# Expert results read from PSUM by VectorE in one operation, with another order of routing and closing

## The edit

VectorE now adds the bias while it reads the product from PSUM; ScalarE's copy is gone, and the PSUM tile is free when VectorE's addition is done. `assign` follows `take_offsets` at once, ahead of the statistics of the first convolution; the counting product stands ahead of that convolution's last column. In the steady turns a chunk's `close_last` moves from the middle of turn t to the first part of turn t+1. The last segment is routed at the end of turn 18 and scattered there, where it was routed at the start of turn 19; chunk 13 closes in turn 19 and not in turn 20.

```diff
     # plan(): when a chunk closes, when the last segment is scattered
-                if c < len(chunks) and c in gathered_at and gathered_at[c] < (t, pos):
+                if c < len(chunks) and c in gathered_at and gathered_at[c] < (t, pos) and (pos or t > NG + 3):
                     closes[t, pos] = c
+                    finishes[(t, pos) if t > NG + 3 else (t + 1, 0)] = c
...
-                    while room > 1 and seg_scatter < len(segs) and (segs[seg_scatter].routed, 1 if t < NG + 3 else 0) <= (t, gap):
+                    while room > 1 and seg_scatter < len(segs) and (segs[seg_scatter].routed - (segs[seg_scatter].routed == NG + 3),
+                                                                    3 if segs[seg_scatter].routed == NG + 3 else 1) <= (t, gap):
...
     # what frees a PSUM tile with a result
-                            place("step", k, expert_result_copied, o_ + 1)
+                            place("step", k, expert_result_ready, o_ + 1)
...
     # sync: the stream of a chunk is loaded behind place 5, and the chunk stored there a turn later
-                for k in (0, 1, 2):
+                for k in (0, 1, 2, 3, 4):
                     expert_rows(t, k)
-                if (t, 1) in CLOSE and (t, 0) not in CLOSE:
-                    load_stream(CLOSE[t, 1])
-                for k in (3, 4, 5):
-                    expert_rows(t, k)
+                if (t, 0) in FINISH:
+                    store_chunk(FINISH[t, 0])
+                expert_rows(t, 5)
                 if on(t + 1):
                     load_x(t + 1)
+                if (t, 1) in CLOSE:
+                    load_stream(CLOSE[t, 1])
...
     # vector
             def bias_results(t, k):
-                for q in RESULTS_AT.get(places(t, k), ()):
-                    dve.wait_ge(expert_result_copied, q + 1)
-                    o = o_tiles[q % ORING]
-                    dve.tensor_tensor(o[:, :, :], o[:, :, :], experts[WHICH[q]][:, :, 192:256], ALU.add).then_inc(expert_result_ready, 1)
+                for step in STEPS_AT.get(places(t, k), ()):
+                    hidden, turned_, q = STEPS[step]
+                    if q is None:
+                        continue
+                    if turned_ is not None:
+                        dve.wait_ge(turned_tile_copied, turned_ + 1)
+                    if hidden is not None:
+                        dve.wait_ge(hidden_ready, hidden + 1)
+                    dve.wait_ge(expert_product_done, q + 1)
+                    wait(dve, expert_result_stored[q % ORING], stored(q % ORING, q - ORING) if q >= ORING else 0)
+                    product = PLACE["step", step][:, 0, 256:512].rearrange("p (n f) -> p n f", n=4)
+                    dve.tensor_tensor(o_tiles[q % ORING][:, :, :], product, experts[WHICH[q]][:, :, 192:256], ALU.add).then_inc(expert_result_ready, 1)
...
-                for s in routed_at(t, True):      # start of the turn
-                    choose(s)
-                    take_offsets(s)
-                    assign(s)
...
                 if (t, 0) in CLOSE:
                     close_first(CLOSE[t, 0])
+                if (t, 0) in FINISH:
+                    close_last(FINISH[t, 0])
                 if on(t - 3):
                     residual(t - 3)
                 bias_results(t, 3)
                 for s in routed_at(t, False):
                     take_offsets(s)
+                    assign(s)
                 if on(t):
                     norm_stats(1, t, relu_done[1], 3 * t + 3)
                 bias_results(t, 4)
...
-                for s in routed_at(t, False):
-                    assign(s)
-                if (t, 0) in CLOSE:
-                    close_last(CLOSE[t, 0])
                 bias_results(t, 5)
...
+                bias_results(t, 7)
                 if on(t + 1):
                     norm_shift(0, t + 1)
-                bias_results(t, 7)
                 if on(t - 2):
                     spread_exponents(t - 2)
                 bias_results(t, 8)
-                if (t, 1) in CLOSE and on(t):
-                    close_last(CLOSE[t, 1])
+                for s in routed_at(t, True):
+                    choose(s)
...
                 bias_results(t, 10)
+                for s in routed_at(t, True):
+                    take_offsets(s)
+                    assign(s)
...
     # scalar, evict()
-                    if result is not None:
-                        wait(act, expert_result_stored[result % ORING], stored(result % ORING, result - ORING) if result >= ORING else 0)
-                        act.activation(o_tiles[result % ORING][:, :, :].rearrange("p n f -> p (n f)"), tile[:, 0, 256:512], ACT.Copy).then_inc(expert_result_copied, 1)
...
     # tensor
-                for s in routed_at(t, True):      # start of the turn
-                    count(s)
...
                 expert_steps(t, 4)
+                for s in routed_at(t, False):
+                    count(s)
                 if on(t):
                     conv(1, t, 2)
-                for s in routed_at(t, False):
-                    count(s)
...
                 expert_steps(t, 10)
+                for s in routed_at(t, True):
+                    count(s)
```

More of the change, by code:

```diff
@@ L57, in plan @@
     steps, at_place, step_place, out_place, open_from = [], {}, {}, {}, {}
-    moves, closes, gathered_at, closed_at = {}, {}, {}, {}
+    moves, closes, finishes, gathered_at, closed_at = {}, {}, {}, {}, {}
     scatter_left = {s.no: s.width for s in segs}
@@ L165, in plan @@
     places = (at_place, moved, act_weights, results)
-    return segs, chunks, seg_of_slot, steps, places, moves, closes, (which, before, shared), buffer, open_from, t
+    return segs, chunks, seg_of_slot, steps, places, moves, (closes, finishes), (which, before, shared), buffer, open_from, t
 WRING, MORE = 4, 8
@@ L277, in build @@
         QR = 4 * 128
-        SEGS, CHUNKS, SEG_OF, STEPS, AT, MOVES, CLOSE, (WHICH, BEFORE, SHARED), BUFFER, OPEN_FROM, TURNS = plan(SIZES, NG)
+        SEGS, CHUNKS, SEG_OF, STEPS, AT, MOVES, (CLOSE, FINISH), (WHICH, BEFORE, SHARED), BUFFER, OPEN_FROM, TURNS = plan(SIZES, NG)
         STEPS_AT, MOVED_AT, ACT_WEIGHTS_AT, RESULTS_AT = AT
@@ L373, in build @@
         expert_product_done = sem("expert_product_done")
-        expert_result_copied = sem("expert_result_copied")
         expert_result_ready = sem("expert_result_ready")
@@ L436, in gains @@
             return table[k][:, :].rearrange("p (w j) -> p w j", w=w).unsqueeze(2).to_broadcast([128, w, GB, J])
-        SEQ = (("ct_late",), ("c10", 0, relu_done[1], 3, 1), ("m0",), ("turned", 2, turned_result_copied, 1, 1),
+        SEQ = (("c10", 0, relu_done[1], 3, 1), ("m0",), ("turned", 2, turned_result_copied, 1, 1),
                ("hacc0", 3, attention_out_ready, 2, 1), ("m1",), ("hacc1", 3, attention_out_ready, 2, 2), ("m2",),
                ("tok", 2, tokens_ready, 2, 2), ("c11", 0, relu_done[1], 3, 2), ("m3",), ("ms", 3, act_step_done, 0, 0),
-               ("cx1", 2, act_step_done, 0, 0), ("m4",), ("c12", 0, relu_done[1], 3, 3), ("ct",), ("var1", 2, act_step_done, 0, 0),
+               ("cx1", 2, act_step_done, 0, 0), ("m4",), ("ct",), ("c12", 0, relu_done[1], 3, 3), ("var1", 2, act_step_done, 0, 0),
                ("cx3", 3, act_step_done, 0, 0), ("m5",), ("c30", 1, relu_done[3], 2, 1), ("var3", 3, act_step_done, 0, 0), ("m6",),
@@ L448, in build @@
                ("v", 2, values_ready, 1, 1), ("q", 2, queries_ready, 1, 1), ("o", 2, act_step_done, 0, 0), ("c20", 0, relu_done[2], 2, 1), ("m9",),
-               ("sc0", 2, masked_scores_ready, 4, 1), ("sc1", 2, masked_scores_ready, 4, 2), ("m10",),
+               ("sc0", 2, masked_scores_ready, 4, 1), ("sc1", 2, masked_scores_ready, 4, 2), ("m10",), ("ct_last",),
                ("sc2", 2, masked_scores_ready, 4, 3), ("sc3", 2, masked_scores_ready, 4, 4),
@@ L463, in place, with routed_at @@
             free_when[key] = (sem_, count)
+        def routed_at(t, last):
+            return [s for s in SEGS if (s.routed == t + 1 == NG + 3 if last else s.routed == t < NG + 3)]
         for t in range(TURNS):
@@ L475, in build @@
                             place("step", k, turned_tile_copied, x_ + 1)
[L476 to L479, removed]
+                elif name in ("ct", "ct_last"):
+                    for s in routed_at(t, name == "ct_last"):
+                        place("ct", s.no, offsets_read, s.no + 1)
                 else:
@@ L494, in on @@
             return 0 <= g < NG
-        def routed_at(t, late):
-            return [s for s in SEGS if s.routed == t and late == (t >= NG + 3)]
         def wait(eng, s, count):
@@ L679, in _ @@
                     zero_rows()
-                for k in (0, 1, 2):
+                for k in (0, 1, 2, 3, 4):
                     expert_rows(t, k)
-                if (t, 1) in CLOSE and (t, 0) not in CLOSE:
-                    load_stream(CLOSE[t, 1])
-                for k in (3, 4, 5):
-                    expert_rows(t, k)
```

(27 more changed lines are left out.)

## The computation

```python
def _L0_ffn_ref(x, gate_w, gate_b, w1, b1, w2, b2, gamma, beta):   # x: layer-normed stream, 128 x 205 tokens of 64
    gate_logits = x @ gate_w + gate_b                              # 16 experts
    topk_vals, topk_idx = jax.lax.top_k(gate_logits, 2)
    topk_w = jax.nn.softmax(topk_vals, axis=-1)
    h = jax.nn.relu(jnp.einsum('bsh,ehf->bsef', x, w1) + b1)       # 64 -> 128
    expert_out = jnp.einsum('bsef,efh->bseh', h, w2) + b2          # 128 -> 64
    sel = jnp.take_along_axis(expert_out, topk_idx[:, :, :, None], axis=2)
    y = x + jnp.sum(topk_w[..., None] * sel, axis=2)
    mu, var = jnp.mean(y, -1, keepdims=True), jnp.var(y, -1, keepdims=True)
    return (y - mu) / jnp.sqrt(var + EPS) * gamma + beta           # added to the stream
```

## Baseline

| what | value |
|---|---|
| time, median of 3 runs (lowest to highest) | 2140.75 us (2133.32 to 2144.8) |
| profiled execution: time, span | 2156.11 us, 2154.4 us |
| PE (TensorE matmul) busy | 1801.7 us (84%) |
| DVE (VectorE) busy | 1404.6 us (65%) |
| ACT (ScalarE) busy | 1227.4 us (57%) |
| POOL (GpSimd) busy | 1137.8 us (53%) |
| mean granted TensorE clock | 0.868 |
| copy of a result by ScalarE, x176 | median 410 ns |
| bias addition by VectorE, x176 | median 420 ns |

### Profiler output for the unedited kernel

The page is one execution under the profiler, slowest core; times in us unless marked ns, Lnnn a source line. Parts: engine busy times, 40 slices in busy tenths (PEclk is TensorE's granted clock), DMA queues, the critical chain, the costliest instruction groups (busy, mean ns, idle before and its releaser), DMA issues.

```text
span 2154.4 us, 33123 instructions
## 1 busy us (share of the span) xinstructions
PE 1801.7 (84%) x9872; PEld 1063.0 (49%) x9872; DVE 1404.6 (65%) x3080; ACT 1227.4 (57%) x2741; POOL 1137.8 (53%) x1036
## 2 busy tenths in 40 slices
PE   3689889899999989998999898989899978763750
PEld 1234444455555555555555555555555555552640
DVE  3343666747487877878787869696958665644052
ACT  2335575648475757676676666676766665441320
POOL 2120111706465757575766657575757476365744
PEclk9899899879799999999999999989999786765555
DMA  4000010224344444444445444454444445564731
GB/s 162 15 18 18 1 46 1 71 81 131 97 134 121 132 119 120 118 133 119 136 114 139 122 128 125 113 137 125 135 121 123 133 128 150 141 176 131 220 76 45
DMA packets 330963, 234.59 MB, mean 109 GB/s; under 512 B 122848, under 2 KB 315232, under 8 KB 330656
## 3 DMA queue, kind: packets, MB, share of 16 engines
q1 hardware_dynamic: 295352, 199.49, 33.3%
q0 software_dynamic: 26624, 26.93, 5.1%
q10 hardware_dynamic: 8808, 6.05, 1.1%
HBM read 169.67 MB, written 62.66 MB: 108 GB/s over the span
## 4 chain that ended last, share of the span: by engine, by line
POOL 45%; issue 37%; DVE 6%; PE 5%; SPq 3%; DMA 2%; ACT 2%; POOLq 0%; ACTq 0%; DVEq 0%
POOL xs_dram L1444 20%; POOL got L1461 15%; POOL act L1391 8%; PE conv_bank L1505 2%; POOL res L1391 2%; SPq L558 1%; SPq L559 1%; ACT x_room L1104 1%; PE double L1616 1%; DVE stats L751 1%; PE double L1605 1%; DVE full L768 0%; DVE full L769 0%; DMA x_tile<-xs_dram 0%; DMA x_room<-in_x 0%
## 5 line engine op out<-in xcount | busy, mean ns | idle before, releaser
L1505 PE MATMUL conv_bank<-act,w_hi 128*128 128x512 f16 x2400 | 746.5, 393 | 61.5 <-POOL act L1391 44.8
L1444 POOL DMA_INDIRECT xs_dram<-rows,slot x416 | 479.7, 1153 | 145.6 <-issue 145.6
L1391 POOL TENSOR_TENSOR act<-full,act 128x512 f16<-128x512 f32 x128 | 199.3, 1582 | 627.5 <-ACT act L1111 627.5
L1461 POOL DMA_INDIRECT got<-es_dram,slot x390 | 384.4, 986 | 180.4 <-issue 116.5
L1505 PE MATMUL conv_bank<-act,w_lo 128*128 128x512 f16 x1200 | 469.6, 391 | 0.0
L1505 PEld LDWEIGHTS conv_bank<-act,w_hi 128*128 128x128 f16 x2400 | 237.4, 101 | 363.8 <-issue 101.0
L1505 PEld LDWEIGHTS conv_bank<-act,w_lo 128*128 128x128 f16 x1200 | 119.9, 100 | 155.2 <-issue 17.5
L1247 ACT ACTIVATE xT<-double 128x256 f32<-128x256 f32 x176 | 66.6, 378 | 225.3 <-PE double L1616 188.8
L1616 PE MATMUL double<-expert,hid 128*128 128x64 f32 x1216 | 174.6, 293 | 5.6 <-ACT hid L1251 5.6
L1251 ACT ACTIVATE hid<-double,expert 128x128 f32<-128x128 f32 x608 | 172.2, 372 | 6.5 <-issue 4.0
L1616 PEld LDWEIGHTS double<-expert,hid 128*128 128x128 f32 x1216 | 168.3, 214 | 8.4 <-issue 6.1
(11 more groups left out here) (264 smaller groups left out, 3503.8 us busy)
## 6 DMA issues: line engine op xcount, KB each, us to landing
expert<-in_experts SPq DMA_DIRECT2D x598, 128.5 KB
x_tile<-xs_dram SPq DMA_DIRECT2D x176, 128.0 KB
es_dram<-o_tile SPq DMA_DIRECT2D x176, 128.0 KB
x_room<-in_x SPq DMA_DIRECT2D x16, 768.0 KB, 4.5
stream<-tok_dram SPq DMA_DIRECT2D x16, 768.0 KB
tok_dram<-tm SPq DMA_DIRECT2D x15, 576.0 KB
xs_dram<-rows,slot POOLq DMA_INDIRECT x416
got<-es_dram,slot POOLq DMA_INDIRECT x390
```

The costliest lines, as they stand in the source:

```text
L1391: last = pool.tensor_tensor(halves(k, 1)[:, w], full_of(k)[:, w], halves(k, 0)[:, w], ALU.subtract)
L1444: pool.indirect_dma_start(xs_dram[s.no % XR], bass.IndirectOffsetOnAxis(ap=slot[0:p, s.no % GR, m, col:col + 1], axis=0), rows[0:p, rows_a ...
L1461: pool.indirect_dma_start(got[BUFFER[c]][0:p, col - first, m, :], None, es_dram[s.no % ER][0:s.slots * QR], bass.IndirectOffsetOnAxis(ap=s ...
L1505: mm = pe.matmul(dst, wt[k][:, o:o + T], src[:, half, w_in, :, kh:kh + J], start=(n == 0), stop=(n == last_n))
```

## Timing with the edit

The edit cost 13.5% of the run time.

The change takes 2427.68 us (median of 4 runs, 2425.37 to 2431.47), the kernel before 2140.18 us in the same comparison: ratio 1.1349, 95% interval 1.1328 to 1.137. The prediction was 2200 us with a range of 2125 to 2240.

The account below looks back on a forecast made before the run. TensorE was taken to bound the kernel from turn 5 to 15. Plus 85 us in steady turns and minus 20 us at the end gave plus 65, shaded to plus 60: 2200 us, range 2125 to 2240.

Parts of the forecast that it names:

- the additions of places 3, 7 and 8: Steady turns: place 4's expert step waits 3.3 us for place 3; logits and output-gate product come together 7.7 us late.
- places 0, 3, 4, 7 and 8: Expert results in a turn whose tiles VectorE's additions free late; places 0 and 4 put at 2 us each.
- The way to the other side: VectorE runs far enough ahead, additions come in time, 59 us and 20.7 us go: 2065 us; faster given 0.18.
- plus 8 us on a turn: Steady turns: net loss of new TensorE waits less the mask wait, in each of some 11 turns.
- 13 us of new waits: Steady turns: TensorE's new waits for tiles that VectorE's additions free late, about 13 us a turn.
- mask waits: Steady turns: TensorE's waits for VectorE's masking of scores, about 5 us a turn, which the moved closing would have removed anyway.
- plus 85 us: Steady turns: the net loss per turn summed over some 11 turns.
- minus 20 us: End of the kernel: last segment routed a turn earlier, so TensorE's 20.7 us wait for counts should go.

Follow-up runs that it names:

- the order alone: The change's new order of routing and closing, with ScalarE's copy put back and freeing the tile: 2141.8 us, ratio 0.9992 against the kernel before.
- all holds: New order with ScalarE's copy kept, but every expert result's PSUM tile freed only by VectorE's addition: 2435.12 us, ratio 1.1346.

## Looking back

### Why the prediction had the cause right and the size wrong

**The main cause: a PSUM tile that had been free after ScalarE's copy is now held until VectorE's addition, which stands late in VectorE's program order.** It was said that expert steps, logits and the output-gate product would wait for the additions of places 3, 7 and 8. Shown: with all else of the new order and ScalarE's copy kept, moving only the release from the copy to the addition took the kernel from 2141.8 to 2435.12 us, beside 2427.68 us for the change.

**The places were right.** The prediction named places 0, 3, 4, 7 and 8 of a turn's twelve. With the copy freeing the tile at these five and the addition at all others, the kernel took 2160.4 us, so the five carry 94% of the holds' cost (274.7 of 293.3 us). Held alone, place 7 cost 115 us and place 3 74 us; places 0, 4 and 8 weren't tried alone.

**The rivals.** The new order isn't the cause: with ScalarE's copy it takes 0.9992 of the time before. Reading PSUM by VectorE isn't either: the loss is whole without it. VectorE's idle time ahead of its addition did grow (from 106.6 us, mostly for ScalarE's copy, to 232.3 us, mostly for ScalarE's activation of the hidden layer). But with the copy kept and only the release moved it grew as well, to 219.3 us, all of it for ScalarE's copy, where it was 119.9 us with the copy as the release. So it comes with the hold, and the wait for the activation isn't needed for the loss. The change can't be run without that wait, as both engines would then read one PSUM bank at once. The Trainium skill, page "PSUM — Partial Sum Buffer", section "PSUM bank collisions raise a hardware error", asks to "semaphore-guard PSUM by bank × quadrant"; no run here shows a collision. The way to the other side that the prediction allowed for, additions that come in time, didn't happen either: TensorE waited 220.6 us for them.

**The step that failed: each new wait was priced at its own length.** The sum put plus 8 us on a turn, 13 us of new waits less 5 us of mask waits, in some 11 turns (plus 85 us; 8 times 11 is 88). The new waits came to 17.1 us a turn, and TensorE's idle time per turn grew by 10.3 us, so this part was near. But a turn grew by 24.2 us: the other 13.9 us are the same matmuls at a lower granted clock (0.86 for 0.96 over the turn; two stretches behind waits had 0.79 and 0.61, so part of each ran at 1.2 and not at 2.4 GHz). The sum had nothing for the clock. Where only place 3's tile was held, a wait of 3.29 us was followed by 12.1 us at 0.72, and the kernel lost 74 us for 51.3 us of such waits. By the two profiles, whose spans differ by 272.5 us, ten steady turns lost 228 us, the three behind them 33 us and the end 13 us.

The trace before had shown the sign. Two rows of TensorE's timeline there, the same four score products without a wait ahead of them and behind the mask wait:

```profile
979.04 0.62 PE L1540 MATMUL double<-arena 64*128 64x205 f32 x4
...
988.31 1.06 PE L1540 MATMUL double<-arena 64*128 64x205 f32 x4 [5.42 <-DVE st L836]
```

The Trainium skill, page "TensorE: Matmul & The Clock Gate", section "HAM oscillation — how this bites in real kernels", describes a loop whose waits throw TensorE back to half rate again and again. By that rule a new wait costs more than its length, and the traces here agree where the wait is new (the 0.72 above).

**The end: minus 20 us expected, nothing gained.** The last segment is routed a turn earlier, and TensorE's wait for its counts did go from 20.7 to 1.6 us (2.0 us with the order alone). But with the order alone the end took 257.7 us against 248.8 us. The wait for the counts had hidden the scatter of the segment before the last, which ended 7 us ahead of that wait's end; now its first tile was waited for, 8.3 us. And 17.6 us of waiting came in between two expert steps, because ScalarE copied the next turned tile only behind its root for a chunk's closing, which waited 18.9 us for VectorE. In the kernel before, VectorE's closing of a chunk stood ahead of the counts; another closing stood in TensorE's way afterwards. In the change the same wait is 15.8 us.

**The mask waits** fell as said, from 59.2 to 18.5 us, and to none in six steady turns. That the moved closing would have removed them anyway isn't borne out: with the order alone 34.9 us of them were left. Its turns were about 1.5 us shorter and its end 8.9 us longer by the profiles; the medians differ by 2.4 us, which is within the noise.

**Open:** why the fused addition costs 52 us more in the new order than in the old one (2427.68 and 2376.0 us). TensorE's waits for the additions are longer there, but which move of the order does it wasn't separated.

### What to carry to other kernels

Saving an operation on an engine that isn't the limit is worth nothing if it hands a buffer's release to an engine that gets to it later: before fusing an eviction, read for each buffer of the ring when its next user starts and when the new last reader ends, in the trace before. Price a new wait of TensorE at its length plus what the clock takes behind it: here the whole loss was 1.3 times the sum of the new waits with all holds (293.3 us for 221.1 us), and 1.4 and 1.6 times with one hold a turn. Then take off the old waits that the new one replaces: with holds only at the seven other places 55.1 us of waits cost 18.6 us, since the longest of them stood where TensorE had waited for the mask before. A wait that is taken away near the end of a kernel is worth only what is left until the next wait behind it; look for that one first, on every engine whose program the moved work passes through.

### What the runs showed of the hardware that was not expected

Waits of TensorE as short as 3.06 and 3.29 us, in a turn where it is busy for some 90% of the time, were followed by matmuls at about half speed for some microseconds: the granted clock was 1.00 ahead of the wait of 3.29 us and 0.72 in the 12.1 us behind it. A wait of 2.54 us, with the new order alone, had four score products behind it take 1.06 us where the same products ahead of it took 0.62 us. The fused addition itself was no dearer: a 128x256 f32 addition took 424 ns (median; 418 ns on average) with one operand from PSUM, and 420 ns with both from SBUF, there with some of up to 1309 ns and 479 ns on average. What stretched those, no run shows.
